# One-core gated delta layer with a ternary FFN: a rounding, two splits and a softplus term change engine or place at the front, and the last group's down product pairs even with odd tiles

**Profile.** One profiled execution on the slowest core, in us unless ns is written; L12 is line 12 of the kernel. 1 busy time (PEld: TensorE's weight loads), 2 busy tenths in 40 slices (PEclk: granted clock), 3 DMA queues, 4 the chain that ended last, 5 costly groups with the idle time before them and its releaser, 6 DMA issues.

```text
span 310.7 us, 7351 instructions
## 1 busy us (share of the span) xinstructions
PE 303.8 (98%) x2604; PEld 216.6 (70%) x2604; DVE 255.2 (82%) x555; ACT 186.1 (60%) x414; POOL 182.5 (59%) x424
## 2 busy tenths in 40 slices
PE   7999999999999999999999999999999999999996
PEld 5999788874545444478788644778876448888885
DVE  6888999999989999999787979497777845459985
ACT  3678898879876463636556454365655405776450
POOL 7298805589980486995475896753467302755400
PEclk9999999999999999999999999999999999999999
DMA  7999910477784307530000049100000790000004
GB/s 181 355 392 390 409 72 2 65 144 94 141 108 81 70 18 135 104 117 2 2 4 1 2 92 212 70 2 2 3 2 0 111 230 34 3 0 2 3 0 135
DMA packets 55412, 29.43 MB, mean 95 GB/s; under 512 B 46800, under 2 KB 48336, under 8 KB 55376
## 3 DMA queue, kind: packets, MB, share of 16 engines
q1 hardware_dynamic: 55056, 28.97, 37.0%
q10 hardware_dynamic: 320, 0.00, 0.1%
HBM read 13.89 MB, written 4.19 MB: 58 GB/s over the span
## 4 chain that ended last, share of the span: by engine, by line
PE 77%; DVE 12%; POOL 5%; issue 4%; ACT 1%; DVEq 0%; POOLq 0%; ACTq 0%
PE ffn L1895 23%; PE pd L1895 8%; PE ffn L1613 7%; PE pd L1810 6%; PE ffn L1810 6%; PE ffn L1781 6%; PE pd L1638 4%; PE lev L1703 3%; PE lev L1824 3%; PE ffn L1601 2%; PE lev L1661 2%; DVE sc L1273 2%; PE oc L1824 1%; DVE X L1211 1%; PE ffn L1627 1%
## 5 line engine op out<-in xcount | busy, mean ns | idle before, releaser
L1895 PE MATMUL ffn<-w_nat,w12T 128*128 128x256 f16 x468 | 63.8, 273 | 0.2 <-DVE q L1460 0.2
L1895 PEld LDWEIGHTS ffn<-w_nat,w12T 128*128 128x128 f16 x468 | 45.0, 98 | 10.7 <-issue 2.6
L697 POOL TENSOR_TENSOR xnT<-xnT,q 128x256 f32<-128x256 f32 x28 | 21.9, 781 | 37.3 <-ACT xnT L1030 26.7
L1781 PE MATMUL ffn<-w_nat,w12T 128*128 128x512 f16 x176 | 39.2, 379 | 0.2 <-DVE xnT L1419 0.2
L1810 PE MATMUL ffn<-w3T,w_nat 128*128 128x512 f16 x176 | 38.6, 379 | 0.0
L1895 PE MATMUL ffn<-w_nat 128*128 128x256 f16 x216 | 32.4, 273 | 0.0
L1810 PEld LDWEIGHTS ffn<-w3T,w_nat 128*128 128x128 f16 x176 | 17.2, 98 | 20.6 <-issue 0.6
L1781 PEld LDWEIGHTS ffn<-w_nat,w12T 128*128 128x128 f16 x176 | 16.8, 98 | 20.7 <-issue 1.5
L1460 DVE SCALAR_TENSOR_TENSOR q<-ffn,w_nat 128x256 f32<-128x256 f32 x33 | 14.0, 423 | 17.3 <-PE ffn L1895 16.9
L1895 PE MATMUL pd<-w_nat 128*128 128x256 f16 x180 | 27.0, 273 | 0.0
L1613 PE MATMUL ffn<-xnT,w_proj 128*128 128x256 f32 x112 | 25.7, 383 | 0.7 <-issue 0.7
(11 more groups left out here) (243 smaller groups left out, 715.8 us busy)
## 6 DMA issues: line engine op xcount, KB each, us to landing
x_sb<-in_L_attn_x_dram SPq DMA_DIRECT2D x16, 256.0 KB, 7.4
out_dram<-x_sb SPq DMA_DIRECT2D x15, 256.0 KB, 2.6
w_nat<-in_L_ffn_w_dram SPq DMA_DIRECT2D x2, 1536.0 KB, 13.2
w_nat<-in_L_ffn_w_dram SPq DMA_DIRECT2D x2, 1408.0 KB, 14.7
w_nat<-in_L_ffn_w_dram SPq DMA_DIRECT2D x2, 1280.0 KB, 13.2
w_proj<-in_L_attn_Wv_dram SPq DMA_DIRECT2D x1, 256.0 KB, 5.1
wo<-in_L_attn_Wo_dram SPq DMA_DIRECT2D x1, 256.0 KB, 13.9
out_dram<-x_sb SPq DMA_DIRECT2D x2, 128.0 KB, 1.7
```

The costliest lines, as they stand in the source:

```text
L697: nc.gpsimd.tensor_tensor(hid_f32(g, u)[:, HP:2 * HP], sig[:, u % 2, HP:2 * HP], up[:, u % 2, HP:2 * HP], ALU.mult).then_inc(pool_hid, 1)
L1781: done = nc.tensor.matmul(bank[n % 3][:, :], w12T[:, a * DT + t, u * P:(u + 1) * P], xT(g)[:, part, t, :], start=t == 0 and part == 0, sto ...
L1895: done = nc.tensor.matmul(out[:, 0:HP], weights[:, t, u * P:(u + 1) * P], tokens[:, part, t, :], start=first and t == 0 and part == 0, sto ...
```

**Timings so far.**

| | before |
|---|---|
| time, median of 3 runs | 312.73 us (312.71 to 312.97) |
| the profiled execution's own time | 312.53 us |
| span of the profiled execution | 310.7 us |
| PE (TensorE matmul) busy | 303.8 us, 98% |
| DVE (VectorE) busy | 255.2 us, 82% |
| ACT (ScalarE) busy | 186.1 us, 60% |
| POOL (GpSimd) busy | 182.5 us, 59% |
| granted TensorE clock, mean | 1.00 |

**Reference program.**

```python
# x: 2 x 1024 x 512 f32; K = 64, V = 128; w1, w2: 1408 x 512; w3: 512 x 1408
h = layernorm(x)                       # eps 1e-5
q, k, v = h @ Wq, h @ Wk, h @ Wv
beta, delta = sigmoid(h @ Wb + bb), softplus(h @ Wd + bd)
# for every token t, with state S (K x V) per batch:
#   S = beta_t[:, None] * S + delta_t[:, None] * outer(k_t, v_t);  o_t = q_t @ S
x = x + o @ Wo
h = layernorm(x)
quantize = lambda w: clip(round(w / (mean(abs(w)) + 1e-8)), -1, 1)
hidden = sigmoid(h @ quantize(w1).T) * (h @ quantize(w2).T)
out = x + hidden @ quantize(w3).T
```

**Modification.** In the front, the rounding of weight tile 0 moves from VectorE to GpSimd, ahead of the statistics of chunk 7 there, and VectorE computes the step sizes before the statistics of chunk 7; the low parts of chunks 0 and 1 are all taken on VectorE, where GpSimd did one of two. GpSimd waits for the completion of each of its roundings, and takes the bias-and-clip of the decay logits of chunks 0, 4 and 5 ahead of their gates. In group 0 the last absolute sum on VectorE comes behind the factor chain of chunk 2, and the broadcast of the mean of w3 by TensorE comes after tile 2, not tile 1. In the last group the pairs are tiles 2p and 2p+1 where they were p and 5+p, so the four sums of a pair fall into tiles 3 to 11 of the stream, where they fell into tiles 7 to 11, and GpSimd's share falls on even tiles.

```diff
-                         "norm2": (6, 11), "apply": (7, 12), ...
+                         "norm2": (6, 11), "apply": (8, 12), ...
-        R12_POOL, R3_POOL = (9, 10), range(2 * DT)
+        R12_POOL, R3_POOL = (0, 9, 10), range(2 * DT)
+        EARLY_POS = (0, 4, 5)
-        d_rows, d_rest = slice(0, JD), slice(JD, 2 * JD)
+        d_rows, d_rest = slice(0, 2 * JD, 2), slice(1, 2 * JD, 2)
-            return keep_at[u] if g == G - 1 and u < JD else hid32[:, u % 2, :]
+            return keep_at[u % 4] if g == G - 1 else hid32[:, u % 2, :]
...
# GpSimd
+            def decay_logit(c):
+
                 pool.wait_ge(z_copied, c + 1)
                 pool.wait_ge(bias_in, 64)
-                nc.gpsimd.tensor_scalar(s.z_pos, kept(c, 2, 3), bias[:, 1:2], 0.0, ALU.add, ALU.max)
+                nc.gpsimd.tensor_scalar(scratch(c).z_pos, kept(c, 2, 3), bias[:, 1:2], 0.0, ALU.add, ALU.max)
...
                     done = nc.gpsimd.tensor_scalar(at, at, inv[:, n:n + 1], ROUND, ALU.mult, ALU.add)
+                    if n == 0:
+                        link(done)
                 done.then_inc(pool_rounded12, 1)
+                pool.wait_ge(pool_rounded12, R12_POOL.index(j) + 1)
...
             make_masks(range(0, 3))
+            decay_logit(0)
             norm(2)
...
             norm2(0)
+            pool.wait_ge(steps_done, 1)
+            round12(0)
             norm(7)
-            xlo(0)
-            xlo(1)
...
             for u in range(UNITS):
+                if u == HT:
+                    pool.wait_ge(quantised3, HT)
+                    pool.wait_ge(quantised12, HT)
+                    for c in EARLY_POS[1:]:
+                        decay_logit(c)
...
# ScalarE
             attn("xhi", 0)
+            sign12(0, (0,))
             guess2(1)
             vcopy(5)
             apply(7)
-            sign12(0)
+            sign12(0, (1,))
...
# VectorE, front
             attn("apply", 0)
+            steps(0)
             mean_var(7)
-            steps(0)
             attn("norm2", 1)
-            round12(0)
+            attn("xlo_0", 0)
+            attn("xlo_1", 0)
+            apply(7)
             quick_norm2(1)
-            apply(7)
-            attn("xlo", 0)
             attn("apply", 1)
             evacuate_T(C - 1)
-            attn("xlo", 1)
+            attn("xlo_0", 1)
+            attn("xlo_1", 1)
             round12(1)
...
# VectorE, group 0
+                    if u < HT:
+                        for s, c in DVE_AT.get((g, u), ()):
+                            attn(s, c)
                     if g == 0 and u == 0:
                         link(absum(11))
                         sum_up(1)
...
-                        if u == 1:
+                        if u == 2:
                             steps(1)
...
# VectorE, last group
             def down_sums(g, p):
 
-                dve.wait_ge(pool_hid, 2 * fast_n(g, JD + p) + 2)
-                link(nc.vector.tensor_tensor(dsum[0][:, p, :], hid_f32(g, p)[:, HP:2 * HP],
-                                             hid_f32(g, JD + p)[:, HP:2 * HP], ALU.add))
-                link(nc.vector.tensor_tensor(dsum[1][:, p, :], dsum[0][:, p, :], hid_f32(g, p)[:, 0:HP], ALU.subtract))
-                nc.vector.tensor_tensor(dsum[3][:, p, :], hid_f32(g, JD + p)[:, 0:HP], dsum[1][:, p, :],
+                even, odd = hid_f32(g, 2 * p), hid_f32(g, 2 * p + 1)
+                dve.wait_ge(pool_hid, 2 * fast_n(g, 2 * p + 1) + 2)
+                link(nc.vector.tensor_tensor(dsum[0][:, p, :], even[:, HP:2 * HP], odd[:, HP:2 * HP], ALU.add))
+                link(nc.vector.tensor_tensor(dsum[1][:, p, :], dsum[0][:, p, :], even[:, 0:HP], ALU.subtract))
+
+            def last_sum(g, p):
+
+                nc.vector.tensor_tensor(dsum[3][:, p, :], hid_f32(g, 2 * p + 1)[:, 0:HP], dsum[1][:, p, :],
                                         ALU.subtract).then_inc(d24_ready, 1)
...
-                    if g == G - 1 and JD <= k - 2 and k < HT:
-                        down_sums(g, k - 2 - JD)
+                    if g == G - 1 and 2 < k < HT:
+                        if k % 2:
+                            down_sums(g, (k - 3) // 2)
+                        else:
+                            last_sum(g, (k - 4) // 2)
...
# TensorE
-                    if g == 0 and u == 1:
+                    if g == 0 and u == 2:
                         spread(1)
...
                 product5(g, HT - 1)
+                pe.wait_ge(hi_ready, g * HT + 2 * JD - 1)
                 for n in range(4):
                     half_block("x", plain(0, 0), left[:, d_rows, :], n, True)
                 product4(g, HT - 1)
+                pe.wait_ge(lo_ready, g * HT + 2 * JD - 1)
```

More of the change, by code:

```diff
@@ L276, in build_gated_delta_ternary_ffn @@
         DVE_NEXT_FAST = {"chain0": (0, 5), "chain1": (0, 5), "masks": (2, 7), "state": (4, 8.5), "resid": (5, 11),
-                         "norm2": (6, 11), "apply": (7, 12), "sums": (None, 12), "xlo": (9, 12), "xloS": (None, 12)}
+                         "norm2": (6, 11), "apply": (8, 12), "sums": (None, 12), "xlo": (9, 12), "xloS": (None, 12)}
         ACT_NEXT_FAST = {"gt": (2, 7), "oT": (4, 9), "xhiN": (8, 12), "xhiS": (9, 12)}
@@ L388, in build_gated_delta_ternary_ffn @@
         keep_at = ([xs[:, b, :, :].rearrange("p s d -> p (s d)").bitcast(f32) for b in range(B)]
-                   + [w_nat[:, WN + at:WN + at + 512] for at in (XS_AT[2][1] + 640, XS_AT[2][1] + 640 + 512, T_END)])
+                   + [hid32[:, n, :] for n in range(2)])
         dsum = [f[:, 0:JD * HP].rearrange("p (j n) -> p j n", j=JD)
@@ L592, in norm @@
                                         ALU.mult, ALU.mult).then_inc(rstd_ready, 1)
+            def decay_logit(c):
+                pool.wait_ge(z_copied, c + 1)
+                pool.wait_ge(bias_in, 64)
+                nc.gpsimd.tensor_scalar(scratch(c).z_pos, kept(c, 2, 3), bias[:, 1:2], 0.0, ALU.add, ALU.max)
             def gates(c):
                 s = scratch(c)
-                pool.wait_ge(z_copied, c + 1)
-                pool.wait_ge(bias_in, 64)
-                nc.gpsimd.tensor_scalar(s.z_pos, kept(c, 2, 3), bias[:, 1:2], 0.0, ALU.add, ALU.max)
+                if c not in EARLY_POS:
+                    decay_logit(c)
                 pool.wait_ge(z_ready, c + 1)
@@ L640, in round3 @@
                 nc.gpsimd.tensor_scalar(at, at, inv[:, 2:3], ROUND, ALU.mult, ALU.add).then_inc(pool_rounded3, 1)
+                pool.wait_ge(pool_rounded3, k + 1)
             def norm2(c):
@@ L658, in xlo @@
             def xlo(c):
[L659 to L672, removed]
+                pool.wait_ge(xT_in, tokens_in(c - 2))
+                if is_fast(c - 2):
+                    pool.wait_ge(xS_in, sums_in(c - 2))
+                pool.wait_ge(xhi_ready, B * c + 2)
+                for n in range(4):
+                    done = nc.gpsimd.tensor_tensor(split_S[c % 2][:, n, 1, :], xsum[:, n, :],
+                                                   split_S[c % 2][:, n, 0, :], ALU.subtract)
+                done.then_inc(xlo0_ready, 1)
             def sums0(c):
@@ L694, in hidden_b @@
                 pool.wait_ge(up_b_ready, n + 1)
-                if g == G - 1 and u > JD + 1:
-                    pool.wait_ge(d24_ready, u - JD - 1)
+                if g == G - 1 and u > 3:
+                    pool.wait_ge(d24_ready, u // 2 - 1)
                 nc.gpsimd.tensor_tensor(hid_f32(g, u)[:, HP:2 * HP], sig[:, u % 2, HP:2 * HP], up[:, u % 2, HP:2 * HP],
@@ L706, in hidden_a @@
                                         ALU.mult).then_inc(pool_hid, 1)
-                if g == G - 1 and u < JD:
+                if g == G - 1 and u % 2 == 0 and u < 2 * JD:
                     pool.wait_ge(pool_hid, 2 * n + 2)
-                    nc.gpsimd.tensor_tensor(dsum[2][:, u, :], hid_f32(g, u)[:, 0:HP], hid_f32(g, u)[:, HP:2 * HP],
+                    nc.gpsimd.tensor_tensor(dsum[2][:, u // 2, :], hid_f32(g, u)[:, 0:HP], hid_f32(g, u)[:, HP:2 * HP],
                                             ALU.subtract).then_inc(d3_ready, 1)
@@ L733, in _ @@
                 if u == 3:
+                    for j in R12_POOL[1:]:
+                        round12(j)
                     pool.wait_ge(steps_done, 2)
-                    for j in R12_POOL:
-                        round12(j)
                     for k in R3_POOL:
@@ L838, in absum, with sign12 @@
                                      accum_out=abs_part[:, n, q:q + 1]).then_inc(abs_done, 1)
-            def sign12(j):
+            def sign12(j, weights=range(2)):
                 if j in R12_POOL:
@@ L844, in sign12 @@
                 else:
-                    act.wait_ge(rounded12, j + 1)
+                    act.wait_ge(rounded12, j)
                 if j >= QS:
                     act.wait_ge(w12_in[j % QS], 16 * (j // QS))
-                for n in range(2):
+                for n in weights:
                     done = nc.scalar.activation(q12[:, j % QS, n, :], nat[n][:, j * D:(j + 1) * D], ACT.Sign,
```

(19 more changed lines are left out.)

**After the run.** Run time stayed within half a per cent, up by 0.38%.

The changed kernel takes 313.77 us (median of 9 runs, 313.49 to 314.51), the kernel before 312.72 us (9 runs, 312.34 to 313.27). The ratio is 1.0038 with a 95% interval of 1.0029 to 1.0048, so the change costs 0.9 to 1.5 us. The forecast was 311.3 us, in a range of 310.5 to 312.5 us.

The account below looks back on a forecast made before the run. TensorE was taken to bound the kernel, busy 303.8 of 310.7 us, so only waits could be won. Terms -0.5 - 0.3 - 0.8 + 0.3 = -1.3 us gave 311.3 us, range 310.5 to 312.5 us.

Parts of the forecast that it names:

- Broadcast of the mean of w3: Group 0: TensorE's 0.5 us stop for the last absolute sum goes once the broadcast comes behind tile 2; about -0.5 us.
- Early logits: Recurrence of chunk 4: its 0.4 us wait for the factor chain shrinks with the logit clip out of that path; -0.3 us.
- Last group: Late tiles of the last group: VectorE's sums, spread over twice as many tiles, no longer idle the weight loads; -0.8 us.
- Front: Before chunk 7's transposes: two roundings on GpSimd start them 0.5 to 1 us late, partly hidden; charged +0.3 us.
- The way to the other side: Front: linked GpSimd roundings run much longer than 1.15 us, holding chunk 7's transposes over 2 us; 313.5 us; slower 0.09.

**Why the prediction was wrong.**

The prediction took 0.5 us off for a wait ahead of the broadcast of the mean of w3, 0.3 us for early decay logits and 0.8 us for new pairs in the last group, and charged 0.3 us for a later front: 1.3 us less than before, 311.3 us. (From 312.7 us this sum gives 311.4.) Measured were 313.77 us against 312.72, so 1.05 us more.

The main cause is two moves inside group 0 for which the sum had no term, so that it put them at nothing without a reason. Both put a short VectorE instruction behind others, where ScalarE and GpSimd stood waiting for it.

- **The second norm of chunk 2, one tile later.** The prediction did not price it. It costs 1.06 us: on the kernel before, this change alone took 313.67 us against 312.61, and the changed kernel with it put back alone took 312.71 us against 313.77. ScalarE's next instruction in order needs that apply. It stood idle for 3.86 us, where it had been idle 2.67 us before, with a sigmoid queued behind for which TensorE then waited 0.40 us. GpSimd's sums of chunk 2 need the apply as well; ScalarE waited for them with the work on tile 10 queued behind, and that gave TensorE's second wait, of 0.54 us.
- **The step size of w3, behind the masks of chunk 2.** Not priced either. VectorE computed it at 85.75 us, before the change at 80.56 us. GpSimd waited for it, rounded w3 later, ScalarE took the signs later, and the evacuation that TensorE needed next came at 91.69 us instead of 89.74. Put ahead of the masks, with nothing else changed, the kernel took 312.66 us against 313.77, and in its trace the 1.00 us that TensorE had lost between tile 3 and the recurrence of chunk 3 was gone. With both moves put right it took 311.78 us, 1.99 us less than the changed kernel. That is more than the 1.05 us of measured loss, and within the predicted range.

With both moves put right the change wins 0.9 us, not 1.3 us. The terms that were in the sum came out as follows.

- **Broadcast of the mean of w3, -0.5 us.** The reason given, that behind tile 2 the sum is long done, holds for the broadcast. The step that failed is to count the freed wait as time won. VectorE still has the absolute sum, the factor chain and hidden tile 1 to deliver before tile 3, and with the chain first it took 7.14 us from hidden tile 0 to hidden tile 1 instead of 6.56. So TensorE, 0.60 us ahead at tile 2, was 0.42 us behind at tile 3 after a wait of 0.63 us. With the sum put back ahead of the factor chain TensorE waited 0.53 us for that chain instead, and from the start of group 0 to tile 3 was only 0.10 us faster than before: by these traces VectorE's work was the limit in either order. Sum, broadcast and step size moved alone on the kernel before made it 315.56 us, because GpSimd there waits for the step size even for two tiles that do not use it; with those two tiles first, 313.55 us.
- **Early logits, -0.3 us.** 312.05 us without and 311.80 us with them, both on the kernel with the new pairs. The mechanism was right: the wait of 0.4 us for the factor chain of chunk 4 was gone. As for the size, 0.25 us is within the spread of the runs, and the two traces show 0.50 us at that place.
- **Last group, -0.8 us.** The mechanism was right, and the size nearly so: alone 312.05 us against 312.61, so -0.56 us, while in its trace TensorE needs 0.74 us less for the late tiles of the last group. Where the rest of the 0.74 us went is not resolved by the runs. The 0.83 us of VectorE that the prediction calls a wait is the duration of one of its three sums.
- **Front, +0.3 us.** Chunk 7 was 1.09 us late, and at the next projection 0.18 us of it was left, as forecast. The new front alone took 312.61 us, the same as the kernel before: what was left of the delay went into the wait ahead of the broadcast, which shrank from 0.54 to 0.21 us. That does not contradict the sum, which took this wait away whole and charged the front beside it: both ways about 0.2 us is left. Whether the front costs anything in the changed kernel is open, since the traces of kernels with the new front start group 0 at 66.58 to 67.12 us, those with the old one at 66.48 to 67.59.
- **The way to the other side.** The prediction saw it in long linked roundings in the front. The two roundings took 1.48 us there, less than the 2.3 us priced. The waits for each rounding's completion did cost time, but on w3 in group 0: without them the changed kernel took 313.35 us, 0.4 us less. That is the smaller part of the 1.05 us. The prediction gave a slower kernel a chance of 0.09, and for another reason than the one that made it slower.

One thing stays open, and one is seen only in single traces. With both moves put right, the absolute sum moved back ahead of the factor chain made the kernel 0.8 us slower; 0.5 us of it is seen in group 0, the rest is not explained. The waits for each rounding's completion cost 0.7 us in that kernel, where GpSimd comes late to w3 and TensorE waits for it through ScalarE; they cost 0.4 us in the changed kernel and 0.3 us with both moves put right. The traces put 0.79, 0.40 and 0.00 us of this between tile 3 and the recurrence of chunk 3, so the price seems to hang on how late GpSimd is.

**What to carry to other kernels.**

In a kernel whose engines follow fixed orders, a move has two prices: what the moved instruction no longer delays, and what it now waits behind. For each moved line, name the next reader on every engine and ask when it wants the result; a wait of 0.5 us taken away at one place was worth nothing, while two small moves past a reader cost 1 us each while the engines' busy times moved by less than 1 us. And a wait that is to be credited also hides other delays ahead of it: a later front alone cost nothing here (312.61 us with and without it) while that wait stood behind it, so such a run does not show what the front costs once the wait is taken away.

**What the runs showed of the hardware.**

GpSimd's small operations ran at two speeds in these traces, by what VectorE did beside them. In the kernel with both moves put right and the absolute sum ahead of the factor chain, a product of 128x32 elements and the copy behind it took 0.50 and 0.48 us beside VectorE's two-input multiplies from SBUF, a second copy 0.46 us beside the rounding that followed them, and in the changed kernel all three took 0.23, 0.21 and 0.21 us beside the absolute sum. I had not expected the place of a VectorE reduction to set GpSimd's pace. With both moves put right, the sum ahead of the chain brought GpSimd to its next long job 1.6 us later by the traces, 0.46 us of which stood there before group 0 began. On the front of before, the sum behind the chain gave 311.25 us against 311.73 ahead of it. These two differ by about as much as their intervals are wide, and that GpSimd's pace makes this difference is not shown; the durations are plain. The Trainium skill has this on its page "SBUF — State Buffer", under "Who interferes with whom": a VectorE instruction with two SBUF inputs contends with a GpSimd instruction that reads SBUF, and a reduction on trn2 never does. The trace agrees, with 0.48 against 0.21 us for the same copy.

A profiled execution's time up to the start of group 0 differed between kernels with the same instructions there (66.64 and 67.10 us with the new front, 66.48 to 67.59 us with the old one), so stage times from single traces were compared from a common start, and totals by the medians of repeated runs.
